# Edge stage of a graph network: the second matrix product as three products of split operands

### Which function is being tuned?

```python
def mish(x):
    return x * jnp.tanh(jax.nn.softplus(x))
src, dst = (edge_index[0], edge_index[1])
edge_feat = jnp.concatenate([x[src], x[dst], edge_attr], axis=-1)
h = mish(edge_feat @ W1 + b1)
messages = mish(h @ W2 + b2)
agg = jax.ops.segment_sum(messages, dst, num_segments=x.shape[0])
u = mish(jnp.concatenate([x, agg], axis=-1) @ W3 + b3)
out = u @ W4 + b4
y = x + out
mu = jnp.mean(y, axis=-1, keepdims=True)
var = jnp.mean(jnp.square(y - mu), axis=-1, keepdims=True)
return (y - mu) * jax.lax.rsqrt(var + LN_EPS) * gamma + beta
```

### What was edited?

W2 and `hid` are each split into a rounded high part and the rest, both of the type fp32r, which TensorE multiplies in a single pass. Three products (high by high, high by low, low by high) replace the f32 one. ScalarE makes the high part of `hid` by a copy and VectorE the low part by a subtraction. To make room, `xn` and `self_in` are copied to DRAM in the first stage; their SBUF space serves as `at_src` and `pre2`, and they are read back during the pair counts, together with `x`, which the node update loaded before. The raw weights lie in the space of the sums `agg`, which are therefore cleared after the split.

```diff
@@ node_products, sync
+                for done, rows, dram in ((s_kept, keep.xn, keep.xn_dram), (s_self, keep.self_in, keep.self_dram)):
+                    sp.wait_ge(done, LEAD + 2 * i + 2)
+                    sp.sem_inc(gate_sp, 1)
+                    sp.dma_start(dram[at(i, 2 * P), :].rearrange("(t p) d -> p t d", p=P),
+                                 rows[:, at(i, 2 * D)].rearrange("p (t d) -> p t d", d=D)).then_inc(s_spilled, 16)
             for u in range(2):
                 sp.wait_ge(s_out[u], 16 * NT // 2 + 16)
+            sp.wait_ge(s_spilled, 16 * NT)
@@ edge_messages, scalar
+                if in_a(g):
+                    act.wait_ge(s_hid, g + 1)
+                    after(act, s_B, GT * (g - 1))
+                    act.activation(hid[:, u, 0, :, :], whole[:, :, :], ACT.Copy).then_inc(s_high, 1)
...
+            act.activation(w2[:, 0, :, :], w2_raw, ACT.Copy).then_inc(s_w_attr, 1)
@@ edge_messages, tensor
-                for k in range(KC):
-                    mm = pe.matmul(pB[:, j % BANKS, :], hid[:, 1 - u, k, j * P:(j + 1) * P], w2[:, k, :],
-                                   start=(k == 0), stop=(k == KC - 1))
+                terms = [(k, mine, other) for k in range(KC) for mine, other in ((0, 0), (0, 1), (1, 0))]
+                for k, mine, other in terms:
+                    mm = pe.matmul(pB[:, j % BANKS, :], hid[:, 1 - u, mine, k, j * P:(j + 1) * P], w2[:, other, k, :],
+                                   start=(k + mine + other == 0), stop=(k == KC - 1 and mine == 1))
...
-                    pe.wait_ge(s_hid, g)
+                    pe.wait_ge(s_low, g)
@@ edge_messages, vector
                     dve.wait_ge(s_cosA, g + 1)
-                    after(dve, s_B, GT * (g - 1))
-                    dve.tensor_tensor(hid[:, u, :, :], pA[:, :, 0:GE], th1[:, :, :], ALU.mult).then_inc(s_hid, 1)
+                    after(dve, s_low, g)
+                    after(dve, s_high, g)
+                    dve.tensor_tensor(whole[:, :, :], pA[:, :, 0:GE], th1[:, :, :], ALU.mult).then_inc(s_hid, 1)
                 take_b(2)
                 if in_c(g):
                     dve.wait_ge(s_cosB, g - 1)
                     dve.tensor_tensor(pre2[:, u, :, :], pre2[:, u, :, :], th2[:, :, :], ALU.mult).then_inc(s_msg, 1)
+                if in_a(g):
+                    dve.wait_ge(s_high, g + 1)
+                    after(dve, s_B, GT * (g - 1))
+                    dve.tensor_tensor(hid[:, u, 1, :, :], whole[:, :, :], hid[:, u, 0, :, :].bitcast(F32), ALU.subtract).then_inc(s_low, 1)
                 take_b(3)
...
+            dve.tensor_tensor(w2[:, 1, :, :], w2_raw, w2[:, 0, :, :].bitcast(F32), ALU.subtract).then_inc(s_w_attr, 1)
+            dve.wait_ge(s_w_attr, 6)
             dve.memset(keep.agg[0:P, :], 0.0).then_inc(s_zero, 1)
             dve.wait_ge(s_zero, 1)
@@ pair_counts, sync
+            for rows, dram in ((keep.self_in, keep.self_dram), (keep.xn, keep.xn_dram), (keep.x, a["x"])):
+                sp.dma_start(rows[:, :].rearrange("p (t d) -> p t d", d=D), dram.rearrange("(t p) d -> p t d", p=P)).then_inc(s_back, 16)
+            sp.wait_ge(s_back, 48)
@@ node_update, sync
-            sp.dma_start(keep.x[:, :].rearrange("p (t d) -> p t d", d=D), a["x"].rearrange("(t p) d -> p t d", p=P)).then_inc(w_in, 16)
```

More of the change, by code:

```diff
@@ L127, in node_products @@
         s_extent, extent_out, extent_in = sem("p1_extent"), sem("p1_extent_out"), sem("p1_extent_in")
+        s_spilled, gate_sp = sem("p1_spilled"), sem("p1_gate_sp")
         s_rng, s_bounds, s_reach = sem("p1_rng"), sem("p1_bounds"), sem("p1_reach")
@@ L332, in edge_messages @@
         w_attr, w_bias = (sb(n, [2 * EDGE_DIM, D], F32R) for n in ("w_attr", "w_bias"))
-        w2 = sb("w2", [128, KC, D])
+        w2 = sb("w2", [128, 2, KC, D], F32R)
         b2_rows, half_pi = sb("b2_rows", [P, D]), sb("half_pi", [128, 1])
         idx_src, idx_dst = (sb(n, [P, 2, GT], I32) for n in ("idx_src", "idx_dst"))
-        at_src, at_dst = (sb(n, [P, 2, GT, D]) for n in ("at_src", "at_dst"))
+        by_groups = lambda rows: rows[:, 0:2 * GT * D].rearrange("p (u j n) -> p u j n", u=2, j=GT)
+        at_src, at_dst = by_groups(keep.xn), sb("at_dst", [P, 2, GT, D])
         attr = sb("attr", [2 * EDGE_DIM, 2, GE])
@@ L339, in edge_messages @@
         BIAS_HIGH, BIAS_LOW = slice(64, 65), slice(96, 97)
-        hid, th1 = sb("hid", [128, 2, KC, GE]), sb("th1", [128, KC, GE])
-        pre2, th2 = sb("pre2", [P, 2, GT, D]), sb("th2", [P, GT, D])
+        whole, th1 = sb("hid_whole", [128, KC, GE]), sb("th1", [128, KC, GE])
+        hid = sb("hid", [128, 2, 2, KC, GE], F32R)
+        pre2, th2 = by_groups(keep.self_in), sb("th2", [P, GT, D])
         hot = sb("hot_dst", [P, GT, P])
-        w_attr_raw, w_bias_raw = (sb(n, [2 * EDGE_DIM, D]) for n in ("w_attr_raw", "w_bias_raw"))
+        w2_raw = keep.agg[:, 0:KC * D].rearrange("p (k n) -> p k n", k=KC)
+        w_attr_raw, w_bias_raw = (keep.agg[:, (KC + n) * D:(KC + n + 1) * D] for n in range(2))
         rest = sb("attr_rest", [EDGE_DIM, GE])
@@ L355, in edge_messages @@
         s_B, s_preB, s_sigB, s_atanB, s_cosB, s_msg = (sem(n) for n in ("B", "preB", "sigmoidB", "arctanB", "cosB", "message"))
+        s_high, s_low = sem("hidden_high"), sem("hidden_low")
         s_w_attr, s_split, s_rest, s_raw = sem("w_attr"), sem("attr_split"), sem("rest"), sem("bias_raw")
@@ L411, in _ @@
                 sp.dma_start(w_bias_raw[row, :], a["L0_gnn_b1"].rearrange("(a n) -> a n", a=1)).then_inc(w_in, 16)
-            sp.dma_start(w2[:, :, :], a["L0_gnn_W2"].rearrange("(k p) n -> p k n", p=128)).then_inc(w_in, 16)
+            sp.dma_start(w2_raw, a["L0_gnn_W2"].rearrange("(k p) n -> p k n", p=128)).then_inc(w_in, 16)
             sp.dma_start(b2_rows[:, :], a["L0_gnn_b2"].rearrange("(a n) -> a n", a=1).broadcast_to([P, D])).then_inc(w_in, 16)
@@ L546, in _ @@
             pe.wait_ge(w_in, 112)
-            pe.wait_ge(s_w_attr, 4)
+            pe.wait_ge(s_w_attr, 6)
             pe.wait_ge(s_rest, 8)
@@ L586, in step @@
                     dve.tensor_tensor(pre2[:, u, :, :], pre2[:, u, :, :], th2[:, :, :], ALU.mult).then_inc(s_msg, 1)
+                if in_a(g):
+                    dve.wait_ge(s_high, g + 1)
+                    after(dve, s_B, GT * (g - 1))
+                    dve.tensor_tensor(hid[:, u, 1, :, :], whole[:, :, :], hid[:, u, 0, :, :].bitcast(F32), ALU.subtract).then_inc(s_low, 1)
                 take_b(3)
+            dve.wait_ge(w_in, 112)
+            dve.wait_ge(s_w_attr, 3)
+            for w, raw, low in ((w_attr, w_attr_raw, slice(EDGE_DIM, 2 * EDGE_DIM)), (w_bias, w_bias_raw, BIAS_LOW)):
+                dve.tensor_tensor(w[low, :], raw[low, :], w[low, :].bitcast(F32), ALU.subtract).then_inc(s_w_attr, 1)
+            dve.tensor_tensor(w2[:, 1, :, :], w2_raw, w2[:, 0, :, :].bitcast(F32), ALU.subtract).then_inc(s_w_attr, 1)
+            dve.wait_ge(s_w_attr, 6)
             dve.memset(keep.agg[0:P, :], 0.0).then_inc(s_zero, 1)
             dve.wait_ge(s_zero, 1)
[L591 to L594, removed]
             add_ends(0, 0, 0)
@@ L612, in pair_counts @@
         s_hot, s_seg, s_tile, s_read, s_zero = (sem(n) for n in ("hot", "seg", "tile", "read", "zero"))
+        s_back = sem("rows_back")
         block = ctx.enter_context(nc.Block())
@@ L739, in _ @@
             pool.memset(half_pi[:, :], HALF_PI).then_inc(s_pi, 1)
-            pool.wait_ge(w_in, 96)
+            pool.wait_ge(w_in, 80)
             def biases(t, u, c):
@@ L786, in _ @@
         def _(pe):
-            pe.wait_ge(w_in, 96)
+            pe.wait_ge(w_in, 80)
             def transposes(t, u, c):
@@ L824, in _ @@
                 dve.tensor_tensor(keep.self_in[:, part], keep.self_in[:, part], keep.agg[0:P, part], ALU.mult).then_inc(s_mish, 1)
-            dve.wait_ge(w_in, 96)
+            dve.wait_ge(w_in, 80)
             dve.wait_ge(s_bias, 2 * NT)
@@ L2144, in build @@
         keep.ends_dram = nc.dram_tensor("ends_rows", (NODES, 2, D), F32, kind="Internal").ap()
+        keep.xn_dram, keep.self_dram = (nc.dram_tensor(n, (NODES, D), F32, kind="Internal").ap() for n in ("xn_rows", "self_rows"))
         keep.extent_dram = nc.dram_tensor("group_extents", (NG, 2), F32, kind="Internal").ap()
```

### What did one profiled run look like?

How to read it: one execution, slowest core, us unless ns; L and a number is a source line. 1 busy time by engine, 2 the same in 40 slices (tenths; PEclk the granted TensorE clock), 3 DMA queues, 4 the chain that set the end, 5 groups by cost and what they waited for, 6 DMA issues and landing times. The chain is left out here.

```text
span 4045.9 us, 51250 instructions
## 1 busy us (share of the span) xinstructions
PE 3293.6 (81%) x15980; PEld 2252.2 (56%) x15981; DVE 1887.3 (47%) x3615; ACT 1215.3 (30%) x1542; POOL 1004.3 (25%) x965
## 2 busy tenths in 40 slices
PE   5679999999986665720999988999899989999753
PEld 2245545444476323400678766886678856787522
DVE  2135545545475253554446533664346534455412
ACT  1146666565501221212123211332113311232210
POOL 0176666656100223431100111001110011000122
PEclk9889999999997767855999999999999999999867
DMA  2155544544101014433000100001000010000035
GB/s 79 61 142 127 128 121 112 126 106 125 29 0 31 23 45 130 119 96 134 1 32 25 56 26 12 27 25 49 26 19 29 15 53 22 31 25 32 21 104 158
DMA packets 164253, 255.20 MB, mean 63 GB/s; under 512 B 71530, under 2 KB 85132, under 8 KB 164145
## 3 DMA queue, kind: packets, MB, share of 16 engines
q0 software_dynamic: 90880, 106.08, 10.2%
q1 hardware_dynamic: 55247, 124.91, 9.3%
q10 hardware_dynamic: 18018, 22.83, 2.4%
HBM read 204.46 MB, written 48.87 MB: 63 GB/s over the span
## 5 line engine op out<-in xcount | busy, mean ns | idle before, releaser
L517 PE MATMUL p_B<-w,hid 128*125 128x512 f32 x1280 | 562.1, 592 | 0.9 <-DVE pre L575 0.9
L1735 ACT ACTIVATE b_area<-b_area,b_neg 125x1250 f32<-125x1250 f32 x160 | 214.1, 1338 | 662.5 <-DVE b_neg L2029 662.5
L517 PEld LDWEIGHTS p_B<-w,hid 128*125 128x125 f32 x1280 | 240.0, 188 | 294.6 <-issue 291.6
L1890 PE MATMUL b_bank<-self_in,b_probT 125*125 125x128 f32 x3200 | 376.3, 273 | 2.4 <-DVE b_area L2062 2.4
L1890 PEld LDWEIGHTS b_bank<-self_in,b_probT 125*125 125x125 f32 x3200 | 364.9, 188 | 20.5 <-issue 20.5
L1859 PE MATMUL b_bank<-b_KT,b_q_parts 128*125 128x512 f32 (+1 forms) x1440 | 321.1, 368 | 30.4 <-DVE b_top L2026 26.0
L2026 DVE CUSTOM_DVE_ANT_0 b_area<-b_bank,b_area 125x1250 f32<-125x1250 f32 x160 | 233.6, 1460 | 240.1 <-PE b_bank L1859 211.8
L1814 PE MATMUL b_bank<-b_zT,b_area 128*128 128x250 f32 x1280 | 283.0, 382 | 4.9 <-ACT b_zT L1694 4.9
L1859 PEld LDWEIGHTS b_bank<-b_KT,b_q_parts 128*125 128x125 f32 x1440 | 236.2, 191 | 73.9 <-DVE b_top L2026 28.0
L1673 POOL TENSOR_TENSOR b_q_parts<-agg,b_q_parts 128x500 fp32r<-128x500 f32 x40 | 46.4, 1159 | 903.4 <-ACT b_q_parts L1730 903.4
L1814 PEld LDWEIGHTS b_bank<-b_zT,b_area 128*128 128x128 f32 x1280 | 249.1, 195 | 37.4 <-issue 5.8
(11 more groups left out here) (325 smaller groups left out, 5407.0 us busy)
## 6 DMA issues: line engine op xcount, KB each, us to landing
b_area<-log_counts SPq DMA_DIRECT2D x40, 610.4 KB
f_w<-in_L_ffn_w ACTq DMA_DIRECT2D x24, 512.0 KB
f_rows<-expert_rows SPq DMA_DIRECT2D x27, 392.0 KB
expert_results<-f_result SPq DMA_DIRECT2D x27, 392.0 KB
attr<-in_attr_T ACTq DMA_DIRECT2D x78, 125.0 KB, 5.6
expert_rows<-no_rows SPq DMA_DIRECT2D x40, 206.0 KB
b_m_w<-in_L_gnn_m_w SPq DMA_DIRECT2D x8, 1024.0 KB
log_counts<-log_pairs SPq DMA_DIRECT2D x10, 610.4 KB
```

The source lines that it names most:

```text
L517: mm = pe.matmul(pB[:, j % BANKS, :], hid[:, 1 - u, k, j * P:(j + 1) * P], w2[:, k, :], start=(k == 0), stop=(k == KC - 1))
L1735: act.activation(prob[:, h % 2, :], prob[:, h % 2, :], ACT.Exp, bias=neg[:, h % 2, :], accum_out=den[:, h % 2, :]).then_inc(s_P, 1)
L1890: mm = pe.matmul(att_sum[:, h * DH:(h + 1) * DH], probT[:, h % 2, t, :], V[:, t * D + h * DH:t * D + (h + 1) * DH], start=(t == 0), stop=( ...
```

### What were the times without the change?

| what | value |
|---|---|
| measured time, median of 3 | 4054.17 us (4053.1 to 4056.34) |
| the profiled execution, and its span | 4047.53 us, 4045.9 us |
| PE, VectorE, ScalarE, GpSimd busy, 608 to 808 us | 197.0, 103.0, 124.1, 127.7 of 200 us |
| granted TensorE clock in that stretch | 1.00 of full speed |
| first transposes of two steps on end in the edge stage | start at 502.37 and 523.08 us |
| VectorE: `hid` (L582), one bias addition (L575) | 2231 ns, 689 ns |
| DMA from 1008 to 1170 us | 20 GB/s |

### Faster or slower?

Change in run time: +0.19%.

The changed kernel takes 4062.53 us (median of 9, 4052.78 to 4067.16) against 4054.17 us before on the same chip: a ratio of 1.0019, 95% interval 1.0010 to 1.0028. The profiled execution took 4057.72 us, with a span of 4056.1 us. The forecast was 4037 us.

A forecast was written before the change was run, and what follows sets the result against it. TensorE bounded the edge stage; a 20.4 us loop through ScalarE and VectorE would replace it. Savings of 11 us there and 15 us at the node update, less 6 and 3, gave 17 us less: 4037 us, range 4005 to 4068.

The forecast's parts named there:

- fits beside the two middle operations: Edge stage, ScalarE: the new copy of the hidden product runs during VectorE's bias addition and message product, adding no time.
- loop through ScalarE and VectorE: Edge stage: 11.9 us from sigmoid table load to first sine, then five VectorE operations, 20.4 us, replaces TensorE as bound.
- TensorE relieved and no longer the bound: Edge stage: 48 single-pass products take about 10.7 us instead of 13.8 us a group, leaving TensorE some 17.7 us.
- as it does now: Edge stage: a group with two visits adds about 3.5 us to the loop, unchanged from the kernel before.
- The subtraction's price: Edge stage, VectorE: the new subtraction was priced like the addition of ends, at 2.3 us.
- The way to the slower side that was named: VectorE and GpSimd slow each other: subtraction 3.3 us, loop 21.4 us, time about 4075 us; chance of slower overall 0.22.
- The node update: After the edge stage: rows of x arrive during the pair counts, taking 15 us off TensorE's 42.2 us wait.
- The costs before the edge stage: Before the first group: about 6 us for splitting W2 and later clearing, about 3 us for the last DRAM copy.

### Why was the prediction wrong?

The forecast was 4037 us, 17 us less; the kernel took 4062.53 us, 0.19% more than before, at a ratio of 1.0019. The time lies in the stated range of 4005 to 4068 us, but at its slow end and by another way than the one that was named for that end, which is luck.

**The main cause.** The new ScalarE copy of the hidden product stands in ScalarE's queue ahead of the load of the next edge attributes and waits for that product, so the load goes out about 7 us later within the step. GpSimd splits the attributes before it issues the next gathers. Its waits for attributes grew from 25.3 to 84.2 us between 300 and 800 us, the gathered rows came late, and VectorE's addition, the one-hot rows and TensorE's visits waited in turn. The mean step of the edge stage rose from 21.63 to 22.25 us, instead of falling. With that load moved ahead of the copy and nothing else changed, the ratio to the kernel before is 0.9923 instead of 1.0019, 39 us less. The delay alone, put into the old kernel without any other part of the change, costs 17 us (ratio 1.0045); about half of that falls into the first three steps of the stage, where other causes are not excluded, and the other 36 steps take 0.30 us more each.

**The step that failed** is the one by which the new ScalarE copy "fits beside the two middle operations", that is, runs while VectorE does the bias addition and the message product, and costs nothing. It did fit as work on ScalarE. What was missed is that ScalarE's queue also issues the load: behind the waiting copy it goes out only once the copy has started, 0.0 to 0.5 us after that in every step (434.48 against 434.01 us in one). The forecast had a loop through ScalarE and VectorE and the work of TensorE; GpSimd's chain of attributes, split and gathers was in neither, although the profile showed GpSimd 128 of 200 us busy.

**Point by point.**

- TensorE relieved and no longer the bound: right. The saving was put at 3.1 us and is about 2.6: a step of one visit in which TensorE never idles takes 20.71 us before, and 18.13 us where it is the bound again, without the subtraction and with the load ahead. The price of a product was right, 0.23 us from start to start. But 48 of them at 0.23 us are 11.0 and not the 10.7 us of the sum, and TensorE is busy with them for 11.9 us a group: the second product behind a visit starts 0.63 us after the first, and the last of each sequence takes 0.39 us.
- The loop through ScalarE and VectorE at 20.4 us (the three functions on ScalarE, then five operations on VectorE, the subtraction among them): the size was right, but it binds only when the gathers are in time. With the load ahead of the copy, the steps of one visit in which VectorE waits 1.5 us or more for the sine take 19.9 to 21.0 us, and the mean step is 0.51 us below that of before, where 0.3 us was forecast. That a group with two visits adds 3.5 us "as it does now" was misread: such steps took 25.89 us before, 5.2 us more than the others.
- The subtraction's price: 2.3 us forecast, 2.24 us measured, right. It is the second thing that holds the gain. Without it alone (the product then leaves out the low part) the kernel is 27 us faster than the changed one; without it and with the load ahead, 98 us faster (ratio 0.9776). With the load ahead, the subtraction is worth 60 us; with the load late only 27 us, since the gathers hold the step then.
- The way to the slower side that was named, VectorE and GpSimd slowing each other until the subtraction takes 3.3 us: the subtraction did not stretch (2235 ns). GpSimd's gathers did, from 1.22 to 1.38 us each in the mean, but as much without the subtraction (1.39 us).
- The node update: 15 us were forecast for the rows of x loaded earlier, 25.4 us came; TensorE's wait fell from 42.2 to 17.0 us.
- The costs before the edge stage: 9 us forecast, 9.1 us measured, but 8.7 us of them are the copies to DRAM at the end of the first stage, and splitting W2 hides behind the first gathers. Of the forecast 9 us, 6 stood for the split and the clearing of the sums and 3 for the copies: that the total fits is luck.

The sum with the measured sizes: 9.1 us before the edge stage, 25.2 in it, -25.4 behind it and 1.4 in the rest are 10.2 us before rounding, the difference of the two spans. The edge stage's +25.2 us, where -11 us was forecast, is the whole error and more. Why the changed kernel gets slower still (ratio 1.0094) when the last bias addition is put ahead of the subtraction stays open in part.

### What carries over to other kernels?

When an instruction that waits is added to an engine, look at what else that engine's queue issues behind it: a transfer that used to go out early now goes out when the wait ends. Before counting a saving on the bounding engine, list every loop between the engines, with the gathers and loads that feed it, and its slack; here the loop of ScalarE and VectorE stood within 2% of the old step (20.4 of 20.7 us), and GpSimd had about 4 us a step to spare, an estimate from its 97.1 us of waiting for TensorE in 500 us, where the load came 7 us later. And put issues of loads ahead of waits that they don't depend on.

### What did the runs show of the hardware?

- A gather's issue on GpSimd takes 1.21 us, and up to 3.3 us when it starts while VectorE is in an operation that reads both operands from SBUF. In the changed kernel the gather started at 434.83 us ended at 437.92, 1.1 us after the message product's end (434.56 + 2.28 = 436.84); the one started at 438.23 ended at 440.08, 1.1 us after the subtraction's end at 438.99. With the attributes' load moved ahead of the copy, two gathers ran beside VectorE's multiplication out of PSUM (589.63 to 591.86 us):

```profile
589.58 1.21 POOL L471 DMA_INDIRECT xn<-ends_rows,idx_src  x1 [0.30 <-issue]
591.10 1.22 POOL L471 DMA_INDIRECT at_dst<-ends_rows,idx_dst  x1 [0.30 <-issue]
592.63 3.19 POOL L471 DMA_INDIRECT xn<-ends_rows,idx_src  x1 [0.30 <-issue]
```

  These two kept their 1.21 and 1.22 us; the third, started in the message product from SBUF (592.45 us), took 3.19 us. The Trainium skill, page "SBUF — State Buffer", section "Who interferes with whom", says that a VectorE operation with two inputs in SBUF contends with a GpSimd instruction that reads SBUF, and that VectorE with at most one SBUF input outside its two-port modes doesn't contend. A gather here reads its row numbers from SBUF, and the trace agrees on both.
- In the changed kernel TensorE idled from 443.03 to 447.21 us; its granted clock from 446 to 452 us was 0.50 (1.2 of 2.4 GHz), and the visit behind that wait took 6.37 us, against 3.70 us for the visit of the step before. Over 300 to 800 us the granted clock was 0.96 instead of 1.00. So part of the loss is not the wait, but slower work behind it.
